# Expert results: stored in slot order by SyncE in the loop, and gathered by GpSimd ahead of the last layer, in place of scatters

## What was changed

SyncE stores each block's 128 result rows as they stand (slot order) with a plain DMA in the loop. The rows that a token needs are then found by their slots (pos_i): for each group GpSimd issues 8 indirect gathers (4 tiles x 2 choices) of 128 rows. Those of groups 0 and 1 stand ahead of GpSimd's work of the last layer; those of groups 2 and 3 stand each in its order ahead of that group's first power (rstd3), and wait until the combine two groups before has freed yb. The spare rows and dst_row with their two VectorE instructions fall away.

```diff
-        y_dram = nc.dram_tensor("y_rows", [P + PAIRS + SLOTS, D], F32).ap()
+        y_dram = nc.dram_tensor("y_rows", [SLOTS, D], F32).ap()
...
-        def load_y(program, n, k):
-            program.dma_start(yb[n % 2][:, k], tiles_in(y_dram[P + k * T:P + (k + 1) * T, :], n)
-                              ).then_inc(yb_in[n][k], 16)
...
-            all_scattered(sp)
-            for n in range(B):
-                if n >= 2:
-                    sp.wait_ge(s["c_x2"], n - 1)
-                for k in range(K):
-                    if (n, k) != (0, K - 1):
-                        load_y(sp, n, k)
+
+            def store_y(b):
+                if b >= LAG:
+
+                    sp.wait_ge(ys_out[(b - LAG) % RING], 16 * ((b - LAG) // RING + 1))
+                    sp.sem_inc(s["ys_free"], 1)
+                sp.wait_ge(s["b_y"], 1 + b + 1)
+                sp.dma_start(y_dram[b * P:(b + 1) * P, :], ys[b % RING][:]).then_inc(ys_out[b % RING], 16)
+
+            for b in range(BLOCKS):
+                store_y(b)
...
-            def scatter(b):
-                if b >= LAG:
-
-                    pool.wait_ge(ys_out[(b - LAG) % RING], 16 * ((b - LAG) // RING + 1))
-                    pool.sem_inc(s["ys_free"], 1)
-                pool.wait_ge(s["b_y"], 1 + b + 1)
-                pool.indirect_dma_start(
-                    out=y_dram, out_offset=bass.IndirectOffsetOnAxis(ap=dst_row[:, b:b + 1], axis=0),
-                    in_=ys[b % RING][:], in_offset=None,
-                ).then_inc(ys_out[b % RING], 16)
-
             pool.wait_ge(xn_out, 16 * (B + 1))
             pool.wait_ge(s["src_done"], 1)
             for b in range(AHEAD):
                 gather(b)
-            pool.wait_ge(s["dst_done"], 1)
-            for b in range(BLOCKS):
-                if b + AHEAD < BLOCKS:
-                    gather(b + AHEAD)
-                scatter(b)
+            for b in range(AHEAD, BLOCKS):
+                gather(b)
+
+            def gather_y(n):
+
+                if n >= 2:
+                    pool.wait_ge(s["c_x2"], n - 1)
+                for t in range(G):
+                    for k in range(K):
+                        at = k * TILES + n * G + t
+                        pool.indirect_dma_start(
+                            out=yb[n % 2][:, k, t, :], out_offset=None, in_=y_dram,
+                            in_offset=bass.IndirectOffsetOnAxis(ap=pos_i[:, at:at + 1], axis=0),
+                        ).then_inc(yb_in[n][k], 16)
+
+            all_scattered(pool)
+            gather_y(0)
+            gather_y(1)
...
-            for stage, n in staggered(((2, rstd3), (20.2, rstd4), (21, before), (32.8, add_mix)), LAG1):
+            order = staggered(((2, rstd3), (20.2, rstd4), (21, before), (32.8, add_mix)), LAG1)
+            for stage, n in order:
+                if stage is rstd3 and n >= 2:
+                    gather_y(n)
                 stage(n)
...
-            pe.wait_ge(s["dst_done"], 1)
+            pe.wait_ge(s["src_done"], 1)
...
-            all_scattered(act)
-            load_y(act, 0, K - 1)
...
-            step(v.scalar_tensor_tensor(spare[:], pair_f[:], 0.5, spare_row, ALU.is_lt, ALU.mult))
-            v.tensor_tensor(dst_row[:], pair_f[:], spare[:], ALU.add).then_inc(s["dst_done"], 1)
...
-                    dve.wait_ge(yb_in[n][k], 16)
+                    dve.wait_ge(yb_in[n][k], 16 * G)
```

More of the change, by code:

```diff
@@ L213, in build @@
         pair_i = sb("pair_i", [P, BLOCKS], I32)
-        spare = sb("spare", [P, BLOCKS])
         src_row = sb("src_row", [P, BLOCKS], I32)
-        dst_row = sb("dst_row", [P, BLOCKS], I32)
         rows = [buf[:, k, g, :] for buf in yb for k in range(K) for g in range(G)]
@@ L233, in build @@
             skip_terms step hot_done prefix_mm counts_done totals_mm dist_done ex_done row_done block_done marks0_done marks1_done inrow_done
-            up_hi_done up_lo_done inv_mm src_done dst_done expert_done weight_done
+            up_hi_done up_lo_done inv_mm src_done expert_done weight_done
             b_xt_mm b_xt b_lo b_up b_th b_gs b_hid b_ht_mm b_ht b_dn b_y ys_free
```

## What the kernel has to compute

```python
def _L0_ffn_ref(x, norm_scale, w_router, w_up, w_down):          # E, H = 8, 352; TOP_K = 2
    skip = x
    xn = rms_norm(x, norm_scale)
    scores = jnp.einsum('bsd,ed->bse', xn, w_router)
    _, ids = jax.lax.top_k(scores, TOP_K)
    c = jnp.take_along_axis(jax.nn.softmax(scores, axis=-1), ids, axis=-1)
    h = jnp.einsum('bsd,ehd->bseh', xn, w_up)
    val, gate = jnp.split(h, 2, axis=-1)
    y = jnp.einsum('bseh,edh->bsed', val * jax.nn.silu(gate), w_down)
    yk = jnp.take_along_axis(y, ids[..., None], axis=2)
    return jnp.sum(yk * c[..., None], axis=2) + skip

x = x + _L0_xattn_ref(ctx_1024, ctx_1024, _layernorm(x), L0_xattn_wi, mask_1xSxS2_bk0)
x = x + _L0_ffn_ref(_layernorm(x), ...)
x = x + _L1_xattn_ref(_layernorm(x), ctx_1024, mask_BxS2_if1, L1_xattn_W, L1_xattn_diagonal)
x = x + _L1_ffn_ref(_layernorm(x), ...)
```

## The kernel as it stood

| | |
|---|---|
| time, median of 3 runs | 236.66 us (235.11 to 239.14) |
| the profiled execution | 237.5 us, span 235.4 us |
| mean granted TensorE clock, share of full speed | 0.872 |
| busy: TensorE / VectorE / ScalarE / GpSimd | 187.1 / 148.5 / 116.3 / 122.1 us |
| gathers of token rows, L385 | 39, 37.7 us busy, 2.5 us from issue to landing |
| scatters of results, L396 | 39, 38.4 us busy |
| loads of y_rows | 8 of 256 KB, 3.5 us from issue to landing |
| first c_combine on VectorE (L1122) | starts at 177.01 us |
| a combine of one k and group | 1.14 us |
| end of the span | 235.4 us |

### Profiler output for the unedited kernel

How to read it: one execution, slowest core, us unless ns; L and a number is a source line. 1 busy time by engine, 2 the same in 40 slices (tenths; PEclk the granted TensorE clock), 3 DMA queues, 4 the chain that set the end, 5 groups by cost and what they waited for, 6 DMA issues and landing times.

```text
span 235.4 us, 4111 instructions
## 1 busy us (share of the span) xinstructions
PE 187.1 (79%) x1176; PEld 159.5 (68%) x1177; DVE 148.5 (63%) x531; ACT 116.3 (49%) x300; POOL 122.1 (52%) x139
## 2 busy tenths in 40 slices
PE   3774965872155899999799999979799788899970
PEld 2563854651155799999699887869688355778660
DVE  3595798876951477776575565557408945667842
ACT  2668886456502355655445454445300377654550
POOL 1354699430017777777777777766611111134380
PEclk9978597555555799999999999999999799799998
DMA  6999111020001221221112112121146300000022
GB/s 158 376 421 333 43 47 45 12 78 0 0 0 45 60 56 47 56 58 47 56 45 56 45 56 56 45 60 45 39 117 169 89 0 4 0 0 3 0 89 89
DMA packets 15001, 17.32 MB, mean 74 GB/s; under 512 B 1916, under 2 KB 12285, under 8 KB 14858
## 3 DMA queue, kind: packets, MB, share of 16 engines
q1 hardware_dynamic: 11962, 11.75, 15.5%
q0 software_dynamic: 2496, 5.12, 8.2%
q10 hardware_dynamic: 528, 0.26, 0.4%
HBM read 12.47 MB, written 4.65 MB: 73 GB/s over the span
## 4 chain that ended last, share of the span: by engine, by line
PE 42%; DVE 15%; DMA 13%; POOL 12%; ACT 8%; issue 7%; POOLq 0%; DVEq 0%; SPq 0%
DMA y_rows<-ys,dst_row 9%; PE bank L575 6%; POOL yb L385 5%; POOL y_rows L396 5%; PE bank L464 5%; PE bank L558 3%; PE bank L566 3%; PE bank L559 3%; PE bank L560 3%; PE bank L486 3%; ACT pr L722 2%; DVE pr L945 2%; PE bank L501 2%; DVE xg L1122 2%; PE bank L540 2%
## 5 line engine op out<-in xcount | busy, mean ns | idle before, releaser
L385 POOL DMA_INDIRECT yb<-xn_rows,src_row x39 | 37.7, 967 | 31.6 <-DVE src_row L1059 20.0
L396 POOL DMA_INDIRECT y_rows<-ys,dst_row x39 | 38.4, 984 | 14.4 <-DMA y_rows<-ys,dst_row 8.8
L346 POOL TENSOR_TENSOR rstd<-ve,power 128x4 f32<-128x4 f32 x20 | 21.4, 1073 | 40.0 <-DVE ve L910 40.0
L575 PE MATMUL bank<-down_sb,hid_t 128*128 (+1 forms) x234 | 34.1, 282 | 3.8 <-issue 2.3
L575 PEld LDWEIGHTS bank<-down_sb,hid_t 128*128 128x128 f32 (+1 forms) x234 | 29.2, 191 | 8.1 <-issue 7.7
L1088 DVE COPY ys<-bank 128x128 f32<-128x128 f32 x39 | 11.4, 291 | 33.7 <-PE bank L575 17.2
L795 ACT ACTIVATE hid_t<-bank 128x384 f32<-128x384 f32 x39 | 19.2, 492 | 24.4 <-PE bank L566 24.3
L558 PE MATMUL bank<-up_hi,rows_hi 128*128 x78 | 29.8, 383 | 1.1 <-issue 1.1
L791 ACT ACTIVATE xk<-bank 128x352 f32<-128x352 f32 x39 | 18.1, 463 | 23.3 <-PE bank L560 23.3
L559 PE MATMUL bank<-up_sb,rows_hi 128*128 x78 | 26.1, 334 | 0.0
L560 PE MATMUL bank<-up_hi,rows_lo 128*128 x78 | 26.1, 334 | 0.0
(11 more groups left out here) (156 smaller groups left out, 377.1 us busy)
## 6 DMA issues: line engine op xcount, KB each, us to landing
up_sb<-in_up_t SPq DMA_DIRECT2D x4, 704.0 KB, 8.1
yb<-y_rows SPq DMA_DIRECT2D x7, 256.0 KB, 3.5
xg<-in_x SPq DMA_DIRECT2D x4, 256.0 KB, 4.9
row_sb<-in_row_no SPq DMA_DIRECT2D x1, 1024.0 KB, 12.7
down_sb<-in_down_t SPq DMA_DIRECT2D x1, 1024.0 KB, 15.4
out_rows<-xh SPq DMA_DIRECT2D x4, 256.0 KB, 2.3
xn_rows<-xn SPq DMA_DIRECT2D x3, 256.0 KB, 2.3
yb<-xn_rows,src_row POOLq DMA_INDIRECT x39, 2.5
```

Source lines behind the costliest of these rows:

```text
L346: nc.gpsimd.tensor_tensor(rstd[n][:, row], ve[n][:, row], power[:], ALU.pow).then_inc(s[signal], 1)
L385: pool.indirect_dma_start(out=rows[b % ROWS], out_offset=None, in_=xn_dram, in_offset=bass.IndirectOffsetOnAxis(ap=src_row[:, b:b + 1], ax ...
L396: pool.indirect_dma_start(out=y_dram, out_offset=bass.IndirectOffsetOnAxis(ap=dst_row[:, b:b + 1], axis=0), in_=ys[b % RING][:], in_offset ...
L575: last = mm(ht_bank[par][:, HP:HP + D], hid_t[par][0:kk, c * P:(c + 1) * P], down_sb[0:kk, c, bass.ds(e, 1), :].rearrange("p o c -> p (o c)"),
```

## Timing with the edit

Run time went up by 11.9%.

| | before | after |
|---|---|---|
| time, median | 237.03 us (4 runs, 235.11 to 239.14) | 265.45 us (4 runs, 262.29 to 266.25) |
| ratio of the times | | 1.1185, interval 1.1031 to 1.1338 |
| the profiled execution | 237.5 us, span 235.4 us | 266.25 us, span 264.4 us |
| last store or scatter starts, lands | 170.81, 173.25 us | 164.61, 166.87 us |
| first read of y_rows starts | 173.40 us | 167.70 us |

The ratios leave out executions more than 1.5% above the kernel's fastest, as the profiled one of the kernel after is (266.25 against 262.29 us), so they can differ a little from the quotient of the medians.

The account below looks back on a forecast made before the run. TensorE was to pace the loop, GpSimd's 32 gathers the way behind it. The fourth power at 224 us plus 33 to 34 us gave a span near 257 us; predicted time 258 us, range 249 to 266.

Parts of the forecast that it names:

- The order of events behind the loop: Last layer: gathers delay each group's power; groups 1, 2 and 3 get theirs at 191, 208 and 224 us.
- What the loop gives back: Expert loop: with stores on SyncE, TensorE sets the pace, 23 steps at 2.07 us, taking off about 8.5 us.
- GpSimd's pace of 2.57 us a block: Middle of the expert loop before the change: GpSimd's gather and scatter set the pace, against TensorE's 2.07 us steps.
- The last stretch: From group 3's power to the end: 33 to 34 us, as groups 0 to 2 will have their scores ready.
- The rival that was named: Last layer: later gathers issued in GpSimd's waits, time about 236 us; chances 0.04 faster, 0.06 within 2%.

## Looking back

### Why the prediction was right, and where its sum was off

**The main cause.** The kernel became 28.4 us slower because 32 indirect gathers of 128 rows each, issued one behind another by GpSimd at 1.25 us (0.95 us and 0.30 us of issue), came to stand between the last store and the last layer, where eight plain loads of SyncE and ScalarE had stood. With these gathers replaced by plain loads, and the stores by SyncE kept, the kernel took 229.31 us: the gathers cost 36.1 us, the stores brought 7.3 us. With half the gathers it took 248.15 us.

**The order of events behind the loop: right, its times in part by luck.** A group's power is GpSimd's instruction for the reciprocal standard deviation, without which the group's tokens can't be normalized. The prediction said that the powers of groups 1, 2 and 3 would run at 191, 208 and 224 us, since each set of gathers waits behind a power and each power behind a combine of gathered rows. They ran at 191.75, 207.24 and 222.70 us. So close a match is luck in part: the first 16 gathers ended 2.3 us later than forecast (187.35 and not 185 us), and the way from a set's last gather to the next power took 4.4 to 4.5 us each time, not the 6 to 7 us forecast. That these hand-offs count beside the gathers was shown by putting the gathers of groups 2 and 3 one power earlier: with the same gathers the span fell by 7.7 us, and the kernel took 256.41 us.

The Trainium skill ("DMA: Bandwidth & Descriptors", section "Issuing engine by pattern") gives plain loads and stores to SyncE and indirect ones to GpSimd, and calls the former generally faster; the trace agrees, with 0.32 us for a store of 64 KB on SyncE's queue against 0.95 us and 0.30 us of issue for a gather of the same size. The Trainium skill ("DMA: Bandwidth & Descriptors", section "Anatomy of one DMA — SWDGE (gpsimd) path") calls descriptor generation small and says that many can be emitted before their cost shows; for gathers of 128 rows this trace does not show a small cost: GpSimd was busy 0.95 us with each and began the next 0.30 us behind it, and here that was the path (how much of the 0.95 us is descriptor generation the trace does not show).

**What the loop gives back: right in kind, 8.5 us forecast, 6.2 us measured.** The prediction took 23 steps of TensorE at 2.07 us, 47.6 us in place of the 56.4 us that they took in the kernel before. Where a turn of the loop of 16 blocks ends, a step takes longer, in both kernels (in the kernel after 3.6 us from 112.94 to 116.53 us, and 2.8 us from 148.32 to 151.14 us), so the 23 steps took 50.7 us (100.48 to 151.14).

A reading behind this term was off as well, though the sum did not use it: GpSimd's pace of 2.57 us a block did not yet hold TensorE back in the middle of the loop. The down projection of the 22nd of the 39 blocks began at 127.74 us before and at 127.39 us after, so up to there TensorE ran at its own pace in both kernels; gathered rows and buffers in hand are the likely reason, which no run tested. The gain lies behind that block: the next 11 steps took 29.3 us before and 23.8 us after. That the chain of waits runs through an engine from 101.63 us on shows from where it had no slack left, not from where TensorE lost time.

**The last stretch: the term that was off.** The prediction took 33 to 34 us from the fourth power (group 3's) to the end, on the ground that groups 0 to 2 would have their scores ready. It was 41.7 us (222.70 to 264.4), and this term is what lies between the 257 us of the sum and the 264.4 us of the span (the power itself came 1.3 us earlier than forecast). Two things were overlooked. VectorE's order puts each group's shift, a small instruction of its normalization, behind the next group's combine, so group 2 could not be normalized before group 3's rows had landed, although its power was done 12.7 us earlier. With the shifts, and the maxima of the scores of groups 0 and 1, moved ahead of those combines, the stretch was 35.2 us and the time 261.16 us. And TensorE, idle while the gathers ran, then worked at a mean granted clock of 0.63 of full speed for 19 us of it; with idle multiplications in its waits the clock was 0.90 and the way from group 2's shift to the end 39.7 us in place of 43.4 us, though the time, 263.61 us, did not fall clear of the noise. The two reasons overlap: with the shifts moved, the clock was back at 1.00 from 230 us on and not from 236 us on. The measured time, 265.45 us, still lay inside the range of 249 to 266 us, but only just.

**The rival that was named**, the strongest way to end not slower, needed the gathers beyond the first group to be issued in GpSimd's waits of the last layer. Those waits were too short: with the gathers in its queue GpSimd idled 3.32 and 4.48 us ahead of the second and third power, and with gathers put into these waits the kernel still took 256.41 us.

### What to carry to other kernels

When irregular access is moved from one side of a buffer to the other, count what it costs on the engine that issues it and ask what that engine's neighbours do meanwhile: here scatters inside a loop ran beside TensorE and cost 7.3 us more than plain stores, while gathers behind it ran as TensorE waited (14.5, 8.3 and 7.7 us at a time) and cost 36.1 us more than plain loads. Where a queue of transfers is spread over an engine's in-order work, follow each engine's program order as far as the last group; one small instruction behind the wrong wait (here a shift of 0.15 us) held back a whole group. An engine that had paced a loop in part can give back less than its pace suggests: here some steps of the loop were slow in both kernels.

### What the runs showed of the hardware

- An indirect gather of 128 rows of 512 bytes mostly kept GpSimd for 0.94 to 0.97 us and 0.30 us of issue (a scatter, in the kernel before, for 0.97 to 0.99 us), whether it read token rows in the loop or results behind it, and beside busy or idle other engines alike. Its data landed 2.5 us from issue at the median, up to 4.6 us; what held the late ones was not tried.
- TensorE's granted clock was 1.00 from 100 to 178 us, in the loop and the idle multiplications behind it. TensorE then waited 14.5, 8.3 and 7.7 us for gathered rows, and the work behind each wait began at 0.50 (190.8 to 194.0, 206.4 to 211.0, 221.8 to 235.0 us). Behind the last wait the clock stayed there although TensorE was busy for 12.4 of the 13.2 us, and from 236.2 us on it was 1.00; a mean of 0.63 over 19.2 us is this mix of the two levels, 1.2 and 2.4 GHz. The eight context multiplications of a group took 1.91 us at the lower (at 223.17 us) and 1.06 us at the higher (at 240.68 us). The Trainium skill ("TensorE: Matmul & The Clock Gate", section "What's actually happening") says that the clock follows how busy TensorE has lately been; the trace agrees, with 0.90 in place of 0.63 over that stretch once the waits were filled.
